# A graph network's first edge pass: TensorE's unrolled program becomes a loop of 40 batches a turn, with its table of addresses in slots of twelve

## The chip, the cores and the metric

The program runs on one core of a Trainium2 chip, in a single launch. The metric is device time in microseconds (us). The core has five engines that run their own instruction streams side by side: TensorE (PE, matrix products), VectorE (DVE), ScalarE (ACT), GpSimd (POOL, which here issues indirect DMAs) and SyncE (SP, which issues plain DMAs). They are ordered only by semaphores: a program waits until a counter has reached a value. Each engine has a sequencer, which reads the instructions in order, does the register arithmetic, loads and waits itself, and hands the rest to the engine proper. In the profile the sequencer of TensorE is "PEldq" or "PEq".

## The reference

A graph of 3125 nodes (features 128 wide, float32) and 100000 edges, sorted by target node, goes through four layers. Each is `x = x + layer(relu(layernorm(x)))`. The change is in the first, a graph convolution with normalised weights:

```python
w = jax.nn.sigmoid(edge_wt)
...
norm = dinv[row_a] * w_a * dinv[col_a]
xw = x @ W_sn
msgs = norm[:, None] * xw[row_a]
out = jax.ops.segment_sum(msgs, col_a, num_segments=N) + bias
```

So for each edge a row of 128 numbers is looked up by its source, scaled by the edge's weight, and added to the row of its target. The layers behind it (a relational one, an edge-weighted one, and a graph convolution followed by two-headed attention) are computed by stages that the change does not touch.

## The kernel before

**Stages.** The edges are first sorted into cells (a tile of 128 target nodes by a window of 256 source nodes, 25 x 13 = 325 cells), and written out as T = 1120 chunks of 128 edges. No chunk crosses a cell. `chunk_tables` makes, per chunk, integers that say where its operands lie. Then come `pass_zero` (called the first pass here), `relation_tables`, `pass_one` (the second pass), `layer2`, `gcn` and `gat`.

**The first pass** takes the 1120 chunks in 160 batches of seven (GZ = 7). In each batch the source rows of the first four chunks (QUAD = 4) are looked up by TensorE: VectorE makes one-hot matrices of the sources (L910), TensorE multiplies them with the node table (`gather`, L996, two matmuls a chunk, since a window is two tiles wide), and ScalarE copies the result out of PSUM (L885). The source rows of the other three chunks are fetched from memory by GpSimd, with one indirect DMA a chunk (L869). VectorE makes seven one-hot matrices of the targets, scaled by the edge weights (L916), and TensorE adds each chunk's product into the sums, 25 column blocks that stay in PSUM for the whole pass (`scatter`, L1002). The operands are float32, and each such matmul shows in the trace as two matmuls and two weight loads. A batch is thus 8 gathers and 7 scatters in the program, 30 matmul records in the trace.

**The order on TensorE** is written by hand: gather(b+1), the four scatters of gathered rows of batch b, a load of the plan, the three scatters of fetched rows of batch b. The waits are: gather(b+1) for VectorE's sources of b+1 (`src_ready`) and ScalarE's copy of b (`rows_out`); the scatters for `dst_ready` (VectorE), `rows_out`, and `landed` (the three DMAs). GpSimd may run four batches ahead, since `fetched` has four buffers (it waits for `summed`). VectorE's and ScalarE's buffers are double. VectorE's program for batch b is: sources of b, targets of b (these wait until the scatters of b-2 are done), and a piece of the relation weights for a later stage (L924 to L931).

**The plan.** Which columns a matmul reads or writes depends on the data. TensorE's addresses are therefore held in registers of its sequencer, which it loads from an SBUF table `plan` with one TENSOR_LOAD: 4 tile offsets for gather(b+1), and 7 column offsets for the scatters of b. A slot of the table is these 11 int32, 44 bytes. Slot b+1 holds what batch b needs. Before every matmul a small register instruction (ISA in the order of the program, FUSED_REGOPS in the trace) turns a loaded value into an address. The kernel before is unrolled over all 160 batches on TensorE, and loads two slots (22 values) in every second batch, from an address that is a constant; the load stands between the scatters of gathered and of fetched rows (L985).

The other engines' programs of this pass, and all of TensorE's second pass, are loops already. The second pass on TensorE has 7 turns of 20 batches and loads 24 values a batch, from slots of 96 bytes (L1296).

Of the kernel before, what the change touches and what calls it, by code (L numbers as in the profile page):

```python
# [7 lines left out]
I32 = mybir.dt.int32  # L8
# [24 lines left out]
T = -(-((E + CELLS * P) // P) // (4 * G)) * 4 * G  # L33
# [15 lines left out]
GZ, QUAD = 7, 4  # L49
# [47 lines left out]
def program(nc, A, out):  # L97
    with ExitStack() as ctx:
# [46 lines left out]
        with ExitStack() as passes:  # L145
            M["sorted"] = sb("sorted", [P, T, NR], F32, passes)
            M["all_nodes"] = sb("nodes", [P, 2 * NW, F], F32, passes)
            M["nodes"] = M["all_nodes"][:, 0:NT, :]
            M["dinv"] = sb("dinv", [P, NT], F32, passes)
            M["index"] = sb("index", [P, DENSE], I32, passes)  # L150
            chunk_tables(nc, A, M, D, sem)
            pass_zero(nc, A, M, D, sem)
            relation_tables(nc, M, D, sem)
            pass_one(nc, A, M, D, sem)
# [369 lines left out]
def spaces(nc, ctx, phase):  # L524

    def sb(name, shape, dt):
        return ctx.enter_context(nc.sbuf_tensor(f"{phase}_{name}", shape, dt))

    def ps(name, shape, dt):
        return ctx.enter_context(nc.psum_tensor(f"{phase}_{name}", shape, dt))  # L530
    return sb, ps


def transposes(nc, pe, h, ident, banks, done, copied, lo=0, hi=NT):

    for m in range(lo // TB, -(-hi // TB)):
        if m >= len(banks):
            pe.wait_ge(copied, m - len(banks) + 1)
        for t in range(TB * m, min(TB * m + TB, NT)):
            last = nc.tensor.transpose(banks[m % len(banks)][:, t % TB, :], h[:, t, :], ident)  # L540
        last.then_inc(done, 1)
# [253 lines left out]
def pass_zero(nc, A, M, D, sem):  # L795

    with ExitStack() as ctx:
        sb, ps = spaces(nc, ctx, "p0")
        s = lambda name: sem(f"p0_{name}")
        NB = 4  # L800
        STEPS = 2 * NB
        BATCHES = T // GZ
        assert T % (NB * GZ) == 0
        LOOPS = T // (NB * GZ)
        LEAD = 3
        plan = sb("plan", [1, BATCHES + 1, QUAD + GZ], I32)
        stage = sb("stage", [P, NB, GZ, NR], F32)
        srcs = sb("srcs", [P, NB, QUAD * P], BF16)
        oh_src = sb("oh_src", [P, 2, 2, QUAD * P], F32)
# [14 lines left out]
        tables_in, iota_done, stage_ready, src_ready, dst_ready = (  # L824
            s(n) for n in ("tables_in", "iota_done", "stage_ready", "src_ready", "dst_ready"))
        gathered, rows_out, summed = s("gathered"), s("rows_out"), s("summed")
        src_in = [s(f"src_in{b}") for b in range(NB)]
        landed = [s(f"landed{b}") for b in range(NB)]
# [5 lines left out]
        @block.sync  # L834
        def _(sp):
            def load(i, b):
                sp.dma_start(srcs[:, b, :], D["src_rows"][bass.ds(i * (NB * GZ) + b * GZ, QUAD), :].rearrange("c e -> (c e)")
                             .partition_broadcast(P)).then_inc(src_in[b], 16)

            sp.dma_start(D["nodes0"].rearrange("(t p) f -> p t f", p=P), M["nodes"][:, :, :]).then_inc(nodes_out, 16)  # L840
            for b in range(NB):
                load(0, b)
            by_batch = lambda k: D["tables"][k:k + 1, 0:T].rearrange("o (a r) -> o a r", r=GZ)
            sp.dma_start(plan[:, 0:BATCHES, 0:QUAD], by_batch(TILE)[:, :, 0:QUAD]).then_inc(tables_in, 16)
            sp.dma_start(plan[:, 1:BATCHES + 1, QUAD:QUAD + GZ], by_batch(COLUMN)).then_inc(tables_in, 16)
            sp.wait_ge(comp_clear, 1)
            sp.dma_start(wbase[:, :, :], A["L1_gnn_weight"].rearrange("b d f -> d b f")).then_inc(weights_in, 16)
            sp.dma_start(wcomp[:, 0:R * B], A["L1_gnn_w_comp"].rearrange("r b -> (r b)").partition_broadcast(P)
                         ).then_inc(weights_in, 16)
            with sp.Fori(1, LOOPS) as i:  # L850
                for b in range(NB):
                    sp.wait_ge(src_ready, i * NB + (b + 1 - NB))
                    load(i, b)
            for b in range(NB):
                sp.wait_ge(src_in[b], 16 * LOOPS)
            sp.wait_ge(nodes_out, 16)
# [123 lines left out]
        @block.tensor  # L980
        def _(pe):
            def plan_of(slot, first, last):

                flat = plan[:, :, :].rearrange("o a n -> o (a n)")
                return nc.values_load_multi_w_load_instructions(  # L985
                    flat[0:1, slot * (QUAD + GZ) + first:slot * (QUAD + GZ) + last], engines=[mybir.EngineType.PE],
                    min_val=0, max_val=(NT - 1) * F, skip_runtime_bounds_check_because=
                    "chunk_tables derives every entry from a count of cells that is between 1 and CELLS")[1]

            def gather(b, tiles):  # L990
                pe.wait_ge(src_ready, b + 1)
                if b:
                    pe.wait_ge(rows_out, b)
                for k in range(QUAD):
                    for half in range(2):
                        ins = nc.tensor.matmul(r_ps[:, k, :], oh_src[:, b % 2, half, k * P:k * P + P],  # L996
                                               table[:, bass.ds(tiles[k] + half * F, F)], start=(half == 0), stop=(half == 1))
                ins.then_inc(gathered, 1)

            def scatter(b, k, col):  # L1000
                row = rows[:, b % 2, k, :] if k < QUAD else fetched[:, b % NB, k - QUAD, :]
                return nc.tensor.matmul(sums[:, bass.ds(col, F)], od[:, b % 2, k, :], row, start=False, stop=True,  # L1002
                                        skip_group_check=True)

            pe.sem_inc(gathered, LEAD)
            for n in range(7):
                ins = nc.tensor.matmul(sums[:, 512 * n:512 * n + 512], M["zeros"][:, 0:P], M["zeros"][:, :],
                                       start=True, stop=True)
            ins.then_inc(summed, LEAD)
            pe.wait_ge(tables_in, 32)  # L1010
            gather(0, plan_of(0, 0, QUAD))
            width = QUAD + GZ
            now = plan_of(1, 0, 2 * width)
            for b in range(BATCHES):
                at = b % 2 * width
                tiles, cols = now[at:at + QUAD], now[at + QUAD:at + width]
                if b + 1 < BATCHES:
                    gather(b + 1, tiles)
                pe.wait_ge(rows_out, b + 1)
                pe.wait_ge(dst_ready, b + 1)  # L1020
                for k in range(QUAD):
                    scatter(b, k, cols[k])
                if b % 2 and b + 3 < BATCHES:
                    then = plan_of(b + 2, 0, 2 * width)
                elif b % 2 and b + 1 < BATCHES:
                    then = list(plan_of(b + 2, 0, width)) + [None] * QUAD + list(plan_of(b + 3, QUAD, width))
                pe.wait_ge(landed[b % NB], 16 * (GZ - QUAD) * (b // NB + 1))
                for k in range(QUAD, GZ):
                    ins = scatter(b, k, cols[k])
                ins.then_inc(summed, 1)  # L1030
                if b % 2:
                    now = then
            for n, (lo, hi) in enumerate(PARTS):
                pe.wait_ge(M["normed"], NORM0 + n + 1)
                transposes(nc, pe, M["h"], M["ident"][:, :], [r_ps], tr_done, tr_copied, lo, hi)
# [894 lines left out]
```

## Time and profile before

| | |
|---|---|
| median of three runs | 4545.68 us (4542.42 to 4547.07) |
| profiled execution, its own time | 4547.73 us |
| profiled execution, span of its records | 4546.0 us |
| TensorE matmuls busy | 3240.7 us (71%) |
| VectorE busy | 3095.6 us (68%) |
| GpSimd busy | 2464.2 us (54%) |
| ScalarE busy | 1247.7 us (27%) |
| mean granted TensorE clock | 0.82 of full speed |

The first pass lies between about 1250 and 2260 us of the span. The busy share of TensorE's matmuls says little by itself: their ends are modelled, and overlapping ones count once. "Idle before, issue" means that an engine stood still and the profile shows no engine that it waited for; the cause is then in its own sequencer, or in a transfer. What a row of the trace calls "PE p_sums L1002" is a scatter of the first pass, and "PE p_r_ps L996" a gather.

### The profile page before, as it was taken

What the parts mean: (1) busy time and instruction counts of PE and PEld (TensorE: products, weight loads), DVE (VectorE), ACT (ScalarE), POOL (GpSimd) and SP (SyncE); (2) the same over time, 40 slices, a digit from 0 to 9 for tenths busy, and PEclk for the clock granted to TensorE, in tenths of its full rate; (3) what the DMA queues carried; (4) which work ended last, traced back from release to release, by engine and by line L of the source; (5) the groups of instructions that cost most, each with busy time, mean ns of one, the idle gap of its engine ahead of it and who ended that gap; (6) DMA issues with size and microseconds to landing.
All of it is one profiled execution on the core that took longest, in us unless ns stands there. A gap on an engine that the chain in (4) does not pass through costs nothing. (4 is left out here: it accounts for less than half of the span.)

```text
span 4546.0 us, 77697 instructions
## 1 busy us (share of the span) xinstructions
PE 3240.7 (71%) x21200; PEld 2639.2 (58%) x21204; DVE 3095.6 (68%) x10862; ACT 1247.7 (27%) x2554; POOL 2464.2 (54%) x2243
## 2 busy tenths in 40 slices
PE   3554545444377777777698788899999889967885
PEld 2322222222277666666644667777777688957775
DVE  9888888887455555555534677788888723269996
ACT  0000000000011111111132012345667600148888
POOL 1677777777144444444301777777776200027886
PEclk9755565555678888887889999999999989989998
DMA  2000000000522222222255223455666577834432
GB/s 78 3 3 3 3 3 3 3 3 3 71 55 52 54 52 52 53 53 52 40 229 246 72 80 106 125 148 163 184 180 188 146 230 238 263 119 158 158 130 65
DMA packets 469749, 439.72 MB, mean 97 GB/s; under 512 B 160668, under 2 KB 427508, under 8 KB 465391
## 3 DMA queue, kind: packets, MB, share of 16 engines
q1 hardware_dynamic: 403951, 349.89, 25.4%
q0 software_dynamic: 65536, 86.18, 8.4%
q8 instruction: 184, 3.01, 0.3%
q14 instruction: 78, 0.64, 0.0%
HBM read 265.51 MB, written 170.34 MB: 96 GB/s over the span
## 5 line engine op out<-in xcount | busy, mean ns | idle before, releaser
L1198 POOL DMA_INDIRECT p_rows<-nodes,index x784 | 816.6, 1042 | 496.3 <-POOLq L1040 224.7
L398 POOL DMA_INDIRECT records<-stage,pos x784 | 782.5, 998 | 359.4 <-issue 237.8
L869 POOL DMA_INDIRECT p_fetched<-nodes,p_index x480 | 481.2, 1003 | 532.4 <-PE p_sums L1002 412.4
L1313 PE MATMUL p_banks<-p_one_src,p_weighted_dst 128*128 128x256 f32 x2240 | 730.5, 420 | 0.0
L506 PE MATMUL rank_ps<-oh_cell,rest 128*128 128x328 bf16 x784 | 352.2, 451 | 500.8 <-DVE lin L441 499.4
L916 DVE TENSOR_SCALAR p_one_dst<-iota_f,p_stage 128x128 f32<-128x128 f32 x1120 | 301.6, 355 | 453.3 <-PE p_sums L1002 452.3
L506 PEld LDWEIGHTS rank_ps<-oh_cell,rest 128*128 128x128 bf16 x784 | 104.4, 133 | 640.4 <-issue 571.7
L1905 POOL TENSOR_TENSOR hT<-hT,gat_cnt 128x1024 f32<-128x1024 f32 (+2 forms) x88 | 185.9, 2126 | 531.8 <-DVE hT L1803 531.7
L996 PE MATMUL p_r_ps<-nodes,p_oh_src 128*128 x2560 | 424.0, 336 | 16.7 <-DVE p_oh_src L910 16.4
L1223 DVE TENSOR_SCALAR p_one_dst<-iota_f,p_stage 128x128 f32<-128x128 f32 x1120 | 269.3, 286 | 237.0 <-PE p_banks L1318 94.1
L996 PEld LDWEIGHTS p_r_ps<-nodes,p_oh_src 128*128 128x128 f32 x2560 | 411.1, 252 | 20.6 <-issue 20.6
L1318 PEld LDWEIGHTS p_banks<-p_rows,p_weighted_dst 128*128 128x128 f32 x2240 | 341.7, 198 | 129.6 <-issue 103.7
L1318 PE MATMUL p_banks<-p_rows,p_weighted_dst 128*128 x2240 | 363.0, 286 | 61.0 <-issue 60.2
L1229 DVE TENSOR_TENSOR p_weighted_dst<-p_one_dst,p_stage 128x512 f32<-128x512 f32 x560 | 384.2, 686 | 0.0
L1002 PE MATMUL p_sums<-p_fetched,p_one_dst 128*128 128x128 f32 x960 | 183.4, 341 | 278.8 <-issue 278.8
L1310 PE MATMUL p_banks<-p_one_dst,p_one_src 128*128 128x128 bf16 x2240 | 321.7, 224 | 69.1 <-DVE p_weighted_dst L1229 57.0
L508 PE MATMUL rank_ps<-oh_cell,tri 128*128 128x328 bf16 x784 | 362.5, 464 | 0.0
L1162 ACT ACTIVATE p_cell<-p_banks 128x512 f32<-128x512 f32 x325 | 194.1, 597 | 603.1 <-PE p_banks L1313 594.6
L1226 DVE TENSOR_SCALAR p_one_src<-iota_f,p_stage 128x256 f32<-128x256 f32 x1120 | 352.2, 355 | 0.0
L1313 PEld LDWEIGHTS p_banks<-p_one_src,p_weighted_dst 128*128 128x128 f32 x2240 | 348.4, 196 | 2.2
L885 ACT ACTIVATE p_rows<-p_r_ps 128x512 f32<-128x512 f32 x160 | 95.6, 597 | 904.3 <-PE p_r_ps L996 904.3
L441 DVE CUSTOM_DVE_ANT_0 junk<-oh_cell,rank_ps 128x328 bf16<-128x328 bf16 x784 | 340.1, 486 | 2.8 <-PE rank_ps L508 2.5
(351 smaller groups left out, 5940.6 us busy)
## 6 DMA issues: line engine op xcount, KB each, us to landing
nodes<-rt_y SPq DMA_DIRECT2D x25, 2048.0 KB, 6.2
counts<-p_cell SPq DMA_DIRECT2D x325, 128.0 KB
raw<-p_cell SPq DMA_DIRECT2D x325, 128.0 KB
l_adj<-raw SPq DMA_DIRECT2D x13, 3200.0 KB, 12.2
gcn_cnt<-counts SPq DMA_DIRECT2D x12, 3200.0 KB, 12.4
gat_cnt<-counts SPq DMA_DIRECT2D x25, 1280.0 KB, 6.0
pen<-p_pen SPq DMA_DIRECT2D x325, 64.0 KB
p_srcs<-src_rows SPq DMA_DIRECT2D x160, 128.0 KB, 3.1
```

Source lines behind the costliest of these rows:

```text
L398: nc.gpsimd.indirect_dma_start(D["records"][:, :], bass.IndirectOffsetOnAxis(ap=pos[b][:, k:k + 1], axis=0), stage[:, b, k, 0:NR], None).t ...
L441: last = nc.vector.tensor_tensor_reduce(out=junk[:, k, :], in0=oh[:, q % NG, k, :], in1=acc[k][:, :], scale=1.0, scalar=0.0, op0=ALU.mult, ...
L506: nc.tensor.matmul(acc[k][:, :], M["rest"][0:P, 0:P], oh[:, (q - 1) % NG, k, :], start=False, stop=True, skip_group_check=True)
L508: last = nc.tensor.matmul(acc[k][:, :], M["tri"][0:P, 0:P], oh[:, q % NG, k, :], start=False, stop=True, skip_group_check=True)
L869: nc.gpsimd.indirect_dma_start(fetched[:, n % NB, k, :], None, D["nodes0"][:, :], bass.IndirectOffsetOnAxis(ap=index[:, at:at + 1], axis=0 ...
L996: ins = nc.tensor.matmul(r_ps[:, k, :], oh_src[:, b % 2, half, k * P:k * P + P], table[:, bass.ds(tiles[k] + half * F, F)], start=(half == ...
L1198: nc.gpsimd.indirect_dma_start(rows[:, k % RING, :], None, D["nodes1"][:, :], bass.IndirectOffsetOnAxis(ap=M["index"][:, k:k + 1], axis=0) ...
L1226: nc.vector.tensor_scalar(os[:, j, k, :], M["iota_f"][:, :], f(k, S_LOC), None, ALU.is_equal)
L1229: nc.vector.tensor_tensor(weighted[:, j, :, :, :], bcast(od[:, j, :, :].unsqueeze(2), [P, 2, 2, P]), bcast(both.unsqueeze(3), [P, 2, 2, P] ...
L1310: nc.tensor.matmul(banks[:, bass.ds(slots[k] + (SUMS + half * P), P)], short(os[:, j, k, half * P:half * P + P]), short(od[:, j, k, :]), s ...
L1313: nc.tensor.matmul(banks[:, bass.ds(slots[k] + (SUMS + W), W)], weighted[:, j, k, 0, :], os[:, j, k, :], start=False, stop=True, skip_grou ...
L1318: nc.tensor.matmul(banks[:, bass.ds(sums[k], F)], weighted[:, j, k, 1, :], rows_flat[:, bass.ds(at[k] * (F // 64), F)], start=False, stop= ...
```

## The change

TensorE's program of the first pass becomes a loop of three turns of 40 batches, and a fourth turn of 40 written out. The semaphore values that it waits for are now the turn's number times a constant plus the old value, so they are held in registers inside the loop. The plan is loaded once per batch, 11 values, from an address that moves with the loop; before it was 22 values in every second batch, from a constant address. A slot of the plan grows from 11 to 12 int32, that is from 44 to 48 bytes; the twelfth is never read. Matmuls, their order, and all other engines' programs are unchanged.

```diff
--- before.py
+++ after.py
@@ -800,10 +800,12 @@
         NB = 4
         STEPS = 2 * NB
         BATCHES = T // GZ
-        assert T % (NB * GZ) == 0
+        SPAN = 40
+        assert T % (NB * GZ) == 0 and BATCHES % SPAN == 0 and SPAN % NB == 0
         LOOPS = T // (NB * GZ)
         LEAD = 3
-        plan = sb("plan", [1, BATCHES + 1, QUAD + GZ], I32)
+        WIDE = QUAD + GZ + 1
+        plan = sb("plan", [1, BATCHES + 1, WIDE], I32)
         stage = sb("stage", [P, NB, GZ, NR], F32)
         srcs = sb("srcs", [P, NB, QUAD * P], BF16)
         oh_src = sb("oh_src", [P, 2, 2, QUAD * P], F32)
@@ -983,14 +985,14 @@
 
                 flat = plan[:, :, :].rearrange("o a n -> o (a n)")
                 return nc.values_load_multi_w_load_instructions(
-                    flat[0:1, slot * (QUAD + GZ) + first:slot * (QUAD + GZ) + last], engines=[mybir.EngineType.PE],
+                    flat[0:1, bass.ds(slot * WIDE + first, last - first)], engines=[mybir.EngineType.PE],
                     min_val=0, max_val=(NT - 1) * F, skip_runtime_bounds_check_because=
                     "chunk_tables derives every entry from a count of cells that is between 1 and CELLS")[1]
 
-            def gather(b, tiles):
-                pe.wait_ge(src_ready, b + 1)
-                if b:
-                    pe.wait_ge(rows_out, b)
+            def gather(i, b, tiles):
+                pe.wait_ge(src_ready, i * SPAN + (b + 1))
+                if not (isinstance(i, int) and i == 0 and b == 0):
+                    pe.wait_ge(rows_out, i * SPAN + b)
                 for k in range(QUAD):
                     for half in range(2):
                         ins = nc.tensor.matmul(r_ps[:, k, :], oh_src[:, b % 2, half, k * P:k * P + P],
@@ -1001,6 +1003,25 @@
                 row = rows[:, b % 2, k, :] if k < QUAD else fetched[:, b % NB, k - QUAD, :]
                 return nc.tensor.matmul(sums[:, bass.ds(col, F)], od[:, b % 2, k, :], row, start=False, stop=True,
                                         skip_group_check=True)
+
+            def body(i, last):
+                now = plan_of(i * SPAN + 1, 0, QUAD + GZ)
+                for b in range(SPAN):
+                    tiles, cols = now[0:QUAD], now[QUAD:QUAD + GZ]
+                    if not (last and b == SPAN - 1):
+                        gather(i, b + 1, tiles)
+                    pe.wait_ge(rows_out, i * SPAN + (b + 1))
+                    pe.wait_ge(dst_ready, i * SPAN + (b + 1))
+                    for k in range(QUAD):
+                        scatter(b, k, cols[k])
+                    if b + 2 < SPAN or b + 1 < SPAN and not last:
+                        now = plan_of(i * SPAN + (b + 2), 0, QUAD + GZ)
+                    elif b + 1 < SPAN:
+                        now = [None] * QUAD + list(plan_of(i * SPAN + (b + 2), QUAD, QUAD + GZ))
+                    pe.wait_ge(landed[b % NB], i * (16 * (GZ - QUAD) * SPAN // NB) + (16 * (GZ - QUAD) * (b // NB + 1)))
+                    for k in range(QUAD, GZ):
+                        ins = scatter(b, k, cols[k])
+                    ins.then_inc(summed, 1)
 
             pe.sem_inc(gathered, LEAD)
             for n in range(7):
@@ -1008,28 +1029,10 @@
                                        start=True, stop=True)
             ins.then_inc(summed, LEAD)
             pe.wait_ge(tables_in, 32)
-            gather(0, plan_of(0, 0, QUAD))
-            width = QUAD + GZ
-            now = plan_of(1, 0, 2 * width)
-            for b in range(BATCHES):
-                at = b % 2 * width
-                tiles, cols = now[at:at + QUAD], now[at + QUAD:at + width]
-                if b + 1 < BATCHES:
-                    gather(b + 1, tiles)
-                pe.wait_ge(rows_out, b + 1)
-                pe.wait_ge(dst_ready, b + 1)
-                for k in range(QUAD):
-                    scatter(b, k, cols[k])
-                if b % 2 and b + 3 < BATCHES:
-                    then = plan_of(b + 2, 0, 2 * width)
-                elif b % 2 and b + 1 < BATCHES:
-                    then = list(plan_of(b + 2, 0, width)) + [None] * QUAD + list(plan_of(b + 3, QUAD, width))
-                pe.wait_ge(landed[b % NB], 16 * (GZ - QUAD) * (b // NB + 1))
-                for k in range(QUAD, GZ):
-                    ins = scatter(b, k, cols[k])
-                ins.then_inc(summed, 1)
-                if b % 2:
-                    now = then
+            gather(0, 0, plan_of(0, 0, QUAD))
+            with pe.Fori(0, BATCHES // SPAN - 1) as i:
+                body(i, False)
+            body(BATCHES // SPAN - 1, True)
             for n, (lo, hi) in enumerate(PARTS):
                 pe.wait_ge(M["normed"], NORM0 + n + 1)
                 transposes(nc, pe, M["h"], M["ident"][:, :], [r_ps], tr_done, tr_copied, lo, hi)
```

The first place is the load of the plan on TensorE, in the second batch of the pass. Before, the load of 22 values stands between the scatters of gathered rows (`p_rows`) and those of fetched rows (`p_fetched`), and ISA is the register work of an address:

```order
L1002 MATMUL p_sums<-p_rows,p_one_dst 128x128
L1002 ISA
L1002 MATMUL p_sums<-p_rows,p_one_dst 128x128
L985 TENSOR_LOAD p_plan
L1002 ISA [waits p0_landed1]
L1002 MATMUL p_sums<-p_fetched,p_one_dst 128x128
L1002 ISA
L1002 MATMUL p_sums<-p_fetched,p_one_dst 128x128
L1002 ISA
L1002 MATMUL p_sums<-p_fetched,p_one_dst 128x128
L996 ISA [waits p0_rows_out,p0_src_ready]
```

Behind this one the next load comes two batches later. In the changed program the same place reads:

```order
L1004 MATMUL p_sums<-p_rows,p_one_dst 128x128
L1004 ISA
L1004 MATMUL p_sums<-p_rows,p_one_dst 128x128
L987 ISA
L987 TENSOR_LOAD p_plan
L1004 ISA [waits p0_landed1]
L1004 MATMUL p_sums<-p_fetched,p_one_dst 128x128
L1004 ISA
L1004 MATMUL p_sums<-p_fetched,p_one_dst 128x128
L1004 ISA
L1004 MATMUL p_sums<-p_fetched,p_one_dst 128x128
L993 REGISTER_ALU
```

One register instruction for the load's address stands ahead of it, and one for the waited value (REGISTER_ALU) ahead of the next gather. Such a load stands in every batch. Before, the next batch (its scatters wait for `landed2`) has none:

```order
L1002 MATMUL p_sums<-p_rows,p_one_dst 128x128
L1002 ISA
L1002 MATMUL p_sums<-p_rows,p_one_dst 128x128
L1002 ISA
L1002 MATMUL p_sums<-p_rows,p_one_dst 128x128
L1002 ISA [waits p0_landed2]
L1002 MATMUL p_sums<-p_fetched,p_one_dst 128x128
L1002 ISA
```

The second place is the end of a turn of the new loop on TensorE, behind the last scatter of its fortieth batch, and what follows once the third turn is over:

```order
L1004 MATMUL p_sums<-p_fetched,p_one_dst 128x128
L1004 ISA
L1004 MATMUL p_sums<-p_fetched,p_one_dst 128x128
L1033 REGISTER_ALU
L1033 COMPARE_AND_BRANCH
L987 TENSOR_LOAD p_plan
L998 ISA [waits p0_rows_out,p0_src_ready]
L998 MATMUL p_r_ps<-nodes,p_oh_src 128x128
```

A counter and a branch come in; if the branch is taken, it leads back to the loop's first register instruction and the load of the turn's first slot. In the turn that is written out the addresses are constants again.

## Rows read from the trace of the kernel before

**Rows 1.** View by windows (span, length, busy per engine, clock, DMA): first and second pass.
```profile
1260.00:2260.00 1000.00, 718.55 (x4769) 700.95 (x4768) 530.69 (x1767) 116.41 (x314) 467.85 (x469) 0.81 0.24 52
2490.00:3620.00 1130.00, 999.95 (x6680) 827.96 (x6681) 895.61 (x2934) 521.07 (x1057) 804.19 (x771) 0.96 0.51 140
```

**Rows 2.** One line's instructions (min/median/max ns, first to last start): the scatters of gathered rows.
```profile
L1002 PE MATMUL p_sums<-p_rows,p_one_dst x1280: 274/275/421, 1260.0 to 2259.1; 128*128 128x128 f32 x183
```

**Rows 3.** Timeline of TensorE (start, length, group, idle before): around one stop.
```profile
1703.19 0.83 PE L1002 MATMUL p_sums<-p_fetched,p_one_dst 128*128 128x128 f32 x6
1703.86 1.95 PE L996 MATMUL p_r_ps<-nodes,p_oh_src 128*128 x16
1705.65 1.06 PE L1002 MATMUL p_sums<-p_rows,p_one_dst 128*128 128x128 f32 x8
1710.25 1.65 PE L1002 MATMUL p_sums<-p_fetched,p_one_dst 128*128 128x128 f32 x6 [3.55 <-issue]
```

**Rows 4.** Line of the plan load: one load in the stop's window, then the 78 middle ones.
```profile
L985 PEldq TENSOR_LOAD <-p_plan x1: 5203/5203/5203, 1704.9 to 1704.9; - x1
...
L985 PEldq TENSOR_LOAD <-p_plan x78: 5197/5204/5227, 1263.3 to 2237.2; - x78
```

**Rows 5.** View of waits, first pass: who waited for whom, total us, times, longest.
```profile
PE p_sums L1002 <- issue: 278.8, 79, 4.0
```

**Rows 6.** Lines of other loads: 4 values; 11; 11 and 7; 24; DVE's 4.
```profile
L985 PEldq TENSOR_LOAD <-p_plan x1: 521/521/521, 1246.2 to 1246.2; - x1
...
L985 PEldq TENSOR_LOAD <-p_plan x1: 2633/2633/2633, 2250.3 to 2250.3; - x1
...
L985 PEldq TENSOR_LOAD <-p_plan x2: 1072/1852/2633, 2250.3 to 2253.0; - x2
...
L1296 PEldq TENSOR_LOAD <-p_plan x140: 1613/1899/2598, 2487.4 to 3614.5; - x140
...
L1234 DVEq TENSOR_LOAD <-p_turn_of x140: 340/346/687, 2483.8 to 3613.9; - x140
```

**Rows 7.** Lines of the sequencer's register work: gathers, scatters, and one separate wait.
```profile
L996 PEldq FUSED_REGOPS  x8: 37/44/51, 1698.6 to 1699.4; - x8
...
L1002 PEldq FUSED_REGOPS  x5: 37/37/37, 1699.7 to 1700.1; - x5
...
L1020 PEldq EVENT_SEMAPHORE  x3: 51/51/51, 1699.6 to 1711.8; - x3
```

**Rows 8.** Timeline of GpSimd, one batch; then the line of the second pass's fetches.
```profile
1704.81 1.01 POOL L869 DMA_INDIRECT p_fetched<-nodes,p_index  x1 [1.41 <-PE p_sums L1002]
1706.12 0.95 POOL L869 DMA_INDIRECT p_fetched<-nodes,p_index  x1 [0.30 <-issue]
1707.38 0.95 POOL L869 DMA_INDIRECT p_fetched<-nodes,p_index  x1 [0.30 <-issue]
...
L1198 POOL DMA_INDIRECT p_rows<-nodes,index x784: 951/956/2197, 2473.8 to 3561.0; - x196
```

**Rows 9.** Timeline of VectorE: first and last step of two batches.
```profile
1699.16 1.89 DVE L916 TENSOR_SCALAR p_one_dst<-iota_f,p_stage 128x128 f32<-128x128 f32 x7 [4.05 <-PE p_sums L1002]
1702.34 0.94 DVE L910 TENSOR_SCALAR p_oh_src<-p_srcs,p_iota_p 128x512 f32<-128x512 bf16 x2
...
1704.13 1.88 DVE L916 TENSOR_SCALAR p_one_dst<-iota_f,p_stage 128x128 f32<-128x128 f32 x7 [0.85 <-PE p_sums L1002]
1706.34 0.98 DVE L910 TENSOR_SCALAR p_oh_src<-p_srcs,p_iota_p 128x512 f32<-128x512 bf16 x2
```

**Rows 10.** Line of the second pass's loop on TensorE: its branch.
```profile
L1301 PEldq COMPARE_BRANCH  x7: 76/3736/4307, 2678.9 to 3623.0; - x7
```

**Rows 11.** Timelines of TensorE: the pass's start, and matmuls at the lower clock.
```profile
1249.87 3.78 PE L996 MATMUL p_r_ps<-nodes,p_oh_src 128*128 x16 [11.33 <-DVE p_oh_src L910]
1256.40 3.78 PE L996 MATMUL p_r_ps<-nodes,p_oh_src 128*128 x16 [2.75 <-DVE p_oh_src L910]
...
1699.27 2.98 PE L996 MATMUL p_r_ps<-nodes,p_oh_src 128*128 x13
```

## The prediction

> **What bounds the kernel now.** I looked at the windows of the two passes first, then at the waits inside the first pass, then at the timelines of single engines there, and last at the sequencers' own rows. The change touches the stretch from about 1250 to 2260 us, and only TensorE's program in it. There no engine is full: TensorE is busy for 72% of the time, VectorE 53%, GpSimd 47%, and the clock is 0.81 of full speed on average. The second pass, built alike but with TensorE in a loop, keeps TensorE busy for 88% at a clock of 0.96 [rows 1]. The scatters run from 1260.0 to 2259.1 us; less 0.8 us for the last batch's own eight matmuls, 159 steps of a batch take 998 us, or 6.28 us each [rows 2].
>
> What TensorE must do in a batch is far less. At full clock its matmul records follow each other in 0.112 us (sixteen start between 1703.86 and 1705.65), so thirty take 3.36 us [rows 3]. The rest is a stop: in every second batch TensorE stands still for about 3.6 us ahead of the scatters of fetched rows, put down to "issue"; 79 such stops sum to 279 us [rows 3, 5]. The trace says what the sequencer does meanwhile. The plan load starts at 1704.9, lasts 5.203 us and ends at 1710.1, and the first matmul behind it starts at 1710.25. All 78 loads in the middle take 5.2 us [rows 3, 4]. The sequencer was 1.8 us ahead of the matmuls when it came to the load (they ended at 1706.71), and that much of the load was covered; 3.55 us were not.
>
> The stop costs twice. Matmuls behind it run at the lower of the two clock levels, 1.2 GHz: thirteen starts span 2.98 us less one extra step, 0.213 us each, where 0.112 us is the step at 2.4 GHz [rows 11]. And all others wait for TensorE: VectorE and GpSimd wait for its scatters [rows 8, 9].
>
> **What a load costs.** This is what the change turns on. By the code and the loads' durations:
> - 22 values from a 44-byte slot with an odd number: 5.20 us, 0.237 us a value [rows 4]
> - 11 values from such a slot: 2.63 us, 0.239 us a value [rows 6]
> - 7 values from an address that is a multiple of 16 bytes: 1.07 us [rows 6]
> - 4 values: 0.52 us for the pass's first, 0.35 us on VectorE, where 140 are the same [rows 6]
> - 24 values from 96-byte slots: 1.61 to 2.60 us, median 1.90, 0.079 us a value [rows 6]
>
> An odd slot of 44 bytes starts at an address that is no multiple of 8 or 16. One reading fits all five: from an address that is a multiple of 16 bytes, four values come in one access of about 0.25 us, and what is left over, or is not so placed, comes one by one at 0.237. So 24 are six accesses, 7 are one and three, 22 are twenty-two. Slots of 48 bytes are such multiples, each of them. Eleven values are then two fours and three singles, five accesses: 0.35 + 0.25 + 3 x 0.237 = 1.31 us. The nearest rows from both sides are 1.07 (7 values) and 1.61 to 1.90 (24); with no help from the place it would be 2.63. I take 1.35.
>
> The Trainium skill (Runtime: NRT & Kernel Launch, Instruction fetch mechanics) gives about 200 ns per register for such loads, "even for bulk". The 22-value load agrees (237 ns), the 24-value load does not (79 ns). By the page eleven values would be an estimated 2.2 us, and the batch would be bound by the sequencer, between my forecast and the second case below.
>
> **The change, part by part.**
>
> *TensorE's sequencer.* Gathers are issued in 0.12 us each, scatters in 0.1 to 0.115; with two separate waits of some 0.1 us a batch takes it 8 x 0.12 + 7 x 0.115 + 0.2 = 2.0 us [rows 7]. The loop adds two register instructions per batch and the load's address; a register instruction fills 0.1 to 0.13 us, so +0.25. With the load it needs 2.0 + 0.25 + 1.35 = 3.6 us. That is above TensorE's 3.36 but below what follows, and a load of 1.35 us lies within the 1.8 us of work that the sequencer has queued when it is not held up.
>
> *What is late next: GpSimd.* Three fetches a batch, starting 1.31, 1.26 and 1.3 us apart: 3.9 us [rows 8]. It cannot go faster however early its buffers come free.
>
> *What is late next: the round through VectorE.* Targets of b wait for the scatters of b-2, then come the relation work and the sources of b+1, then gather(b+1) and scatter(b). VectorE needs from 1699.16 to 1703.28 for the longest of its four kinds of batch and from 1704.13 to 1707.32 for the shortest, 3.65 us in the middle [rows 9]. Add 0.1 us to start it (1704.02 to 1704.13) and 0.2 to hand over, 3.36 us of matmuls, 0.2 for the last one's end, and 0.3 for the load: the sequencer starts this round without a lead, has won about 1.1 us when it reaches the load, and 1.35 does not fit under that. It sums to 7.8 us for two batches, 3.9 us each.
>
> So two limits stand at 3.9 us. They will get in each other's way. The second pass shows how much: its 784 fetches take 1087.2 us, 1.388 each, where 1.26 is the step without a wait; three at that rate are 4.16 us [rows 8]. I take 4.15 us a batch. Bounds: 3.85 below (GpSimd alone), 4.4 above.
>
> 159 x (6.28 - 4.15) = 339 us saved.
>
> *The clock.* It is inside the 4.15: with TensorE busy for 3.36 of 4.15 us, and gaps of some tenths instead of 3.6 us, I expect it near the second pass's 0.96.
>
> *The loop's branch.* In the second pass a taken branch costs 3.4 to 4.3 us, the last, not taken, 0.08 [rows 10]. Here two are taken: at most 7.5 us. TensorE's queue covers 1.8 us of each, and GpSimd goes on fetching meanwhile, but VectorE does not. I take +5. A page speaks against the change here: the Trainium skill (Runtime: NRT & Kernel Launch, Instruction fetch mechanics) says that a taken branch out of the fetched window forces a fetch before execution goes on. The second pass's branches agree in kind, and their 3.7 us is what I use.
>
> *The start.* Today the first large load runs from 1250.9, and gather(1) starts at 1256.40 though it is free after 1253.7 [rows 11]. A load of 1.35 us gives back 2.5 us.
>
> *At nothing:* the wider plan is written by the same two small transfers before the pass. The constant addresses of the last turn save some 0.25 us of sequencer time a batch, under GpSimd's limit. Later stages are shifted, not changed.
>
> Sum, against the profiled execution's own 4547.7 us: - 339 - 2.5 + 5 = 4211 us. The median of the runs is 2 us lower: 4209, say 4210.
>
> **Rivals.**
>
> *Loads are paid by the value.* If place and padding do nothing, eleven values cost 2.63 us, and the sequencer needs 2.0 + 0.25 + 2.63 = 4.9 us, with hold-ups 4.95. The odd and the large loads of this pass speak for it, the 24-value loads against it. 159 x 1.33 = 211 saved: 4337 us.
>
> *The clock stays low half of the time.* A load per batch makes a gap in every batch, and a clock that fell at each would need (3.36 + 30 x 0.213) / 2 = 4.9 us a batch, about 4330 us. Against it: the second pass has one load a batch, gaps too, and 0.96.
>
> *Slower than before.* The same mechanism at full strength: if the gap in every batch holds TensorE at 1.2 GHz for the whole pass, thirty matmuls take 6.39 us, 0.11 more than now, with the load covered: 159 x 0.11 + 5 - 2.5 = +20 us, 4566 us. It decides from the point where no batch is left at 2.4 GHz; today each stop of 3.6 us is followed by a return to it.
>
> *The stop is not the load.* If TensorE waited for the fetched rows (landed) and the load only stood beside it, nothing would change: 4546 us. But only every second batch stops, and each has its DMAs; the matmuls start 0.15 us after the load's end.
>
> **Chances.** Forecast (3.85 to 4.4 us a batch) 0.70; paid by the value 0.15; half the clock 0.09; slower 0.03; no change 0.03. A measurement of this kernel tells about 0.2% from no change. So faster 0.94, same 0.02, slower 0.04. The likeliest case alone runs from 4160 to 4255; the range has to take in the second and third case as well: 4160 to 4340.
>
> **What would show it.** In the profile after: TENSOR_LOAD rows of the first pass at about 1.3 us and constant; no "issue" idle of 3.6 us ahead of the scatters of fetched rows; 4.15 us from batch to batch; GpSimd's fetches nearly without waits for scatters; the clock above 0.9 in the stretch; two branches of some 3.7 us. Loads of 2.6 us would show the second case, and a clock near 0.65 with short loads the third. The prediction fails if a batch takes over 4.5 us while the loads are short, since then a limit that I have not seen has come up.

## The result

The changed kernel takes 4185.34 us (median of four runs, 4177.77 to 4195.2) against 4545.35 us; the ratio is 0.921, with a 95% interval of 0.9188 to 0.9232. Its profiled execution took 4195.2 us with a span of 4193.5. Forecast were 4210 us in a range of 4160 to 4340, and 4160 to 4255 for the likeliest case alone. The profiled execution is the slowest of the four.

### The profile page after: what moved, and what is told of

Its sections match the earlier page's. It is cut to its first block and busy times, and to the rows that moved or that the text cites. A ratio compares the mean times of both kernels' runs of the same rounds, so it can differ in the third digit from the quotient of the medians.

```text
span 4193.5 us, 78053 instructions
## 1 busy us (share of the span) xinstructions
PE 3108.5 (74%) x21200; PEld 2490.7 (59%) x21204; DVE 3097.8 (74%) x10862; ACT 1248.0 (30%) x2554; POOL 2464.6 (59%) x2243
## 5 line engine op out<-in xcount | busy, mean ns | idle before, releaser
L998 PE MATMUL p_r_ps<-nodes,p_oh_src 128*128 x2560 | 325.3, 281 | 43.4 <-DVE p_oh_src L912 41.9
L998 PEld LDWEIGHTS p_r_ps<-nodes,p_oh_src 128*128 128x128 f32 x2560 | 303.0, 194 | 55.0 <-issue 54.2
L1313 PEld LDWEIGHTS p_banks<-p_one_dst,p_one_src 128*128 128x128 bf16 x2240 | 224.9, 100 | 175.9 <-issue 87.4
L378 ACT ACTIVATE stage<-edge 128x104 f32 (+1 forms) x98 | 28.0, 289 | 977.4 <-DMA records<-stage,pos 971.2
```

The costliest lines, as they stand in the source:

```text
L1313: nc.tensor.matmul(banks[:, bass.ds(slots[k] + (SUMS + half * P), P)], short(os[:, j, k, half * P:half * P + P]), short(od[:, j, k, :]), s ...
```

## The profile after

The loads of the plan and the scatters of gathered rows (min/median/max ns, first to last start), against [rows 4] and [rows 2]:

```profile
L987 PEldq TENSOR_LOAD <-p_plan x161: 525/1318/1355, 1248.4 to 1899.4; - x161
...
L1004 PE MATMUL p_sums<-p_rows,p_one_dst x1280: 275/275/421, 1258.8 to 1902.3; 128*128 128x128 f32 x183
```

A load of eleven values takes 1.318 us. The scatters run from 1258.8 to 1902.3 us; less the last batch's own 0.8 us, that is 642.7 us for 159 steps, 4.04 each where it was 6.28. The span is 352.5 us shorter and this one stretch 355.6: all of the gain is here, and the rest of the program together takes 3 us longer.

The windows of the first and of the second pass, against [rows 1]:

```profile
1260.00:1900.00 640.00, 586.76 (x4732) 550.64 (x4733) 530.50 (x1766) 115.05 (x311) 466.53 (x471) 0.99 0.40 81
2133.00:3263.00 1130.00, 994.31 (x6658) 821.45 (x6656) 893.33 (x2923) 521.25 (x1057) 808.71 (x771) 0.96 0.52 140
```

Nearly all of the pass's matmul records (4732, before 4769 in 1000 us) now lie in 640 us, TensorE is busy for 92% of them, and the clock is at 0.99. The second pass reads as before. Of the pass's 4800 matmul records, 1615 start while the granted clock is at its lower level before, and 59 now. Their lengths alone do not tell this: 1616 last over 0.35 us before and 283 now, but most of the 283 stand alone, one or two in a batch, at full clock (it is 1.00 from 1427.4 to 1587.6 us). With [rows 3, 5] the old pass can be added up: 4800 steps of 0.112 us are 538, 1615 of them 0.101 us longer are 163, the stops are 279; together 980 of 998 us. Of the 356 us that went, the stops made 279 and the clock 157 (1556 records by 0.101 us), and the difference, about 80, came back as smaller waits, the single slow records and the two branches.

The timeline of TensorE now (start, length, group, idle before and releaser), against [rows 3]:

```profile
1499.70 2.05 PE L998 MATMUL p_r_ps<-nodes,p_oh_src 128*128 x16 [0.39 <-DVE p_oh_src L912]
1501.58 1.06 PE L1004 MATMUL p_sums<-p_rows,p_one_dst 128*128 128x128 f32 x8
1502.86 0.93 PE L1004 MATMUL p_sums<-p_fetched,p_one_dst 128*128 128x128 f32 x6 [0.22 <-issue]
1503.63 1.95 PE L998 MATMUL p_r_ps<-nodes,p_oh_src 128*128 x16
1505.41 1.06 PE L1004 MATMUL p_sums<-p_rows,p_one_dst 128*128 128x128 f32 x8
1506.58 0.93 PE L1004 MATMUL p_sums<-p_fetched,p_one_dst 128*128 128x128 f32 x6
1507.36 2.05 PE L998 MATMUL p_r_ps<-nodes,p_oh_src 128*128 x16
```

The scatters of gathered rows end at 1502.64, those of fetched rows start at 1502.86: of the 3.55 us are 0.2 left, or nothing, as behind 1505.41. What remains stands ahead of the gathers, and is for VectorE. The waits of the pass (who for whom, total us, times, longest) confirm it, against [rows 5]:

```profile
DVE p_one_dst L918 <- PE p_sums L1004: 93.6, 114, 7.1
POOL p_fetched L871 <- issue: 134.3, 433, 0.7
POOL p_fetched L871 <- PE p_sums L1004: 37.1, 42, 6.8
PE p_r_ps L998 <- DVE p_oh_src L912: 30.6, 43, 4.2
PE p_sums L1004 <- issue: 14.6, 66, 0.3
```

Before, the waits of VectorE and of GpSimd for the scatters were:

```profile
DVE p_one_dst L916 <- PE p_sums L1002: 452.3, 143, 6.7
POOL p_fetched L869 <- PE p_sums L1002: 412.4, 134, 4.9
```

TensorE's own 279 us of "issue" are 14.6, and VectorE and GpSimd, which waited for its scatters for 452 and 412 us, now do so for 94 and 37.

The branch of the new loop, against [rows 10], and the timeline around the first taken one:

```profile
L1033 PEldq COMPARE_BRANCH  x3: 76/3752/3976, 1415.9 to 1746.9; - x3
...
1416.67 0.83 PE L1004 MATMUL p_sums<-p_fetched,p_one_dst 128*128 128x128 f32 x6
1421.60 3.78 PE L998 MATMUL p_r_ps<-nodes,p_oh_src 128*128 x16 [4.09 <-DVE p_oh_src L912]
1425.17 1.91 PE L1004 MATMUL p_sums<-p_rows,p_one_dst 128*128 128x128 f32 x8
1427.79 1.95 PE L998 MATMUL p_r_ps<-nodes,p_oh_src 128*128 x16
```

It stands at 1415.9 and takes 3.75 us. TensorE is idle for 4.09, and the gathers behind it take 3.78 us in place of 1.95: they run at the lower clock. From this batch's scatters to the next it is 9.4 us, where a batch of that place in VectorE's loop takes 3.7 to 3.9. A taken branch costs about 5.6 us here.

## The experiments

All are edits of the changed kernel but the first, which edits the kernel before. A step is, as above, the time between the first and the last scatter of gathered rows, less 0.8 us, by 159. Medians are compared by their ratio to the kernel before on the same chip.

**Only the padding (e1).** The unrolled kernel with slots of twelve values:

```diff
-        plan = sb("plan", [1, BATCHES + 1, QUAD + GZ], I32)
+        WIDE = QUAD + GZ + 1
+        plan = sb("plan", [1, BATCHES + 1, WIDE], I32)
...
+            sp.dma_start(plan[:, 1:BATCHES + 1, QUAD + GZ:WIDE], by_batch(COLUMN)[:, :, 0:1]).then_inc(tables_in, 16)
...
-            width = QUAD + GZ
+            width = WIDE
```

Expected:

> The kernel before, unrolled, with only the slot of the plan widened from 11 to 12 values: loads of 24 values in every second batch from slots of 48 bytes. (The twelfth value is filled with a copy of a column offset by one more small transfer ahead of the pass; it is loaded and not used.) Theory (a load costs about 0.25 us per access, and an access takes four values where the address is a multiple of 16 bytes): the load falls from 5.2 to 1.6 to 1.9 us, nearly all under the 1.8 us of queued work; a batch takes 3.9 to 4.1 us and the kernel 4175 to 4195 us, all of the gain without the loop. Rival (the loop, or the address that moves, makes the load cheap): loads of 5.2 to 5.7 us, a batch of 6.3 us and about 4545 us.

Measured: 4195.52 us, ratio 0.9224 (0.9204 to 0.9243). Its loads and scatters:

```profile
L987 PEldq TENSOR_LOAD <-p_plan x82: 521/1618/1634, 1248.3 to 1899.3; - x82
...
L1004 PE MATMUL p_sums<-p_rows,p_one_dst x1280: 274/275/276, 1257.7 to 1905.0; 128*128 128x128 f32 x183
```

Two values more are loaded, and the load falls from 5.20 to 1.62 us. The step is 4.07 us, and the time is half a microsecond above the 4175 to 4195 that I had expected. The padding alone gives the whole gain; on top of it the loop and the load in every batch add nothing.

**The loop without the padding (e2).**

```diff
-        WIDE = QUAD + GZ + 1
+        WIDE = QUAD + GZ
```

> The changed kernel with slots of 11 values (44 bytes), nothing else. Theory: every fourth slot begins at a multiple of 16 bytes, so one load in four takes 1.32 us and three take 2.63 us; the sequencer then needs about 2.25 + 2.63 = 4.9 us in three batches of four, 4.65 us on average; the pass grows by 159 x 0.6 = 95 us and the kernel takes about 4280 us (4250 to 4310). Rival (loop or moving address is what helps): loads stay at 1.3 us and the time at 4185 us. Rival (paid by the value whatever the place): loads of 1.3 us too, since nothing of the count changes.

Measured: 4334.55 us, ratio 0.9531 (0.9511 to 0.9551). All loads of the pass, and two neighbouring ones in a window:

```profile
L987 PEldq TENSOR_LOAD <-p_plan x161: 525/2634/2669, 1246.4 to 2041.2; - x161
...
L987 PEldq TENSOR_LOAD <-p_plan x2: 1323/1981/2639, 1508.4 to 1513.0; - x2
```

Loads of eleven values take either 2.64 or 1.32 us; their mean over the pass is 2.30, which is three of the one to one of the other. The address decides. Every second slot of 44 bytes starts at a multiple of 8, but only every fourth, at a multiple of 16, loads in 1.32 us. The scatters, one stop in the timeline, and a window:

```profile
L1004 PE MATMUL p_sums<-p_rows,p_one_dst x1280: 274/275/422, 1258.0 to 2044.1; 128*128 128x128 f32 x183
...
1506.22 0.93 PE L1004 MATMUL p_sums<-p_fetched,p_one_dst 128*128 128x128 f32 x6 [1.46 <-issue]
...
1460.00:1650.00 190.00, 142.73 (x1156) 133.83 (x1155) 126.94 (x428) 28.66 (x78) 113.21 (x114) 0.99 0.31 65
```

The step is 4.94 us, more than the 4.65 that I had expected, and the time lies outside my 4250 to 4310: batches with a long load take 4.9 to 5.2 us, not 4.9, and the batch whose load is short still takes 4.6, as it is VectorE's longest; the two branches add 0.07. A batch of 5.04 us less its load of 2.64 leaves 2.4 us for the sequencer's other work, where my sum had 2.25. That it also stands at its waits is my reading of this; no run shows it. TensorE stands still for 1.4 to 1.5 us in three batches of four, and the granted clock is 0.99 all the same.

Without the padding this kernel is still 4.7% faster than the one before, which has no padding either. The likely reason is the one load in every batch: each stop is shorter, and one load in four is short. Whether the loop has a part in it is not shown, since no run writes out one load a batch from such slots.

**Written out, one load a batch (e3).**

```diff
-        SPAN = 40
+        SPAN = BATCHES
...
-            with pe.Fori(0, BATCHES // SPAN - 1) as i:
-                body(i, False)
-            body(BATCHES // SPAN - 1, True)
+            body(0, True)
```

> The changed kernel without the loop: all 160 batches written out, one load of 11 values per batch from a constant address, slots of 48 bytes. Theory: loads of 1.32 us, and the two taken branches (3.75 us each) and a register instruction or two per batch are gone: 5 to 12 us faster than the loop, 4173 to 4182 us. Rival (the branches are wholly absorbed by GpSimd's lead): the same as the changed kernel within 3 us.

Measured: 4177.0 us, ratio 0.918 (0.9158 to 0.9201). Loads of 1.317 us, and a step of 3.92 us:

```profile
L987 PEldq TENSOR_LOAD <-p_plan x161: 524/1317/1337, 1252.5 to 1885.3; - x161
...
L1004 PE MATMUL p_sums<-p_rows,p_one_dst x1280: 274/275/421, 1264.3 to 1888.2; 128*128 128x128 f32 x183
```

From its first to its last scatter the pass is 19.6 us shorter than the loop's. Two branches of 5.6 us are 11. With e9 below the rest can be divided: its loop keeps the register instructions for the moving address and the moving wait values, and its branches are cheap. Its pass is 14.0 us shorter than that of the changed kernel and 5.6 us longer than this one, so 14 went with the two dear branches, and 5.6 with the register instructions and the six cheap branches. These are single traces; the intervals of the medians overlap.

**Twelve values a load (e4).** The loop, with loads of the whole slot (and one more small transfer ahead of the pass, as in e1, to fill the twelfth value):

```diff
-                now = plan_of(i * SPAN + 1, 0, QUAD + GZ)
+                now = plan_of(i * SPAN + 1, 0, WIDE)
...
-                        now = plan_of(i * SPAN + (b + 2), 0, QUAD + GZ)
+                        now = plan_of(i * SPAN + (b + 2), 0, WIDE)
```

> The changed kernel with loads of all twelve values of a slot (the twelfth filled by one more small transfer and not used). Theory: three accesses of four values, 0.35 + 2 x 0.25 = 0.85 us, although one value more is loaded. The sequencer has 0.45 us more per batch: the gaps ahead of the scatters of fetched rows (62 us in all in the changed kernel) mostly go, but GpSimd's three fetches (3.8 us) and VectorE's round stand, so a batch goes from 4.04 to about 3.95 us: 4165 to 4180 us. Rival (paid by the value): a load of 1.32 x 12 / 11 = 1.44 us and no gain.

Measured: 4177.11 us, ratio 0.9179 (0.9156 to 0.9202).

```profile
L988 PEldq TENSOR_LOAD <-p_plan x161: 522/849/1069, 1252.7 to 1879.6; - x161
...
L1005 PE MATMUL p_sums<-p_rows,p_one_dst x1280: 275/275/421, 1262.4 to 1884.1; 128*128 128x128 f32 x183
```

Twelve values take 0.85 us, eleven 1.32. The step is 3.91 us although the branches are still there.

**What limits the pass now: VectorE's relation work ahead of it (e5), a fetch less (e6), both and twelve values (e7).** In e5:

```diff
-                    if not last:
-                        relation_weights(i, 2 * b)
-                        relation_weights(i, 2 * b + 1)
-                if not last:
-                    relation_weights(i, B)
...
             v.wait_ge(weights_in, 32)
+            with v.Fori(0, LOOPS - 1) as i:
+                for step in range(B + 1):
+                    relation_weights(i, step)
             with v.Fori(0, LOOPS - 1) as i:
                 body(i, False)
```

> The changed kernel with VectorE's relation weights, which are spread over the batches of the pass, all computed ahead of the pass (the pass starts some 100 us or more later; only the step from batch to batch is read). Theory (every fourth step of 4.5 us is VectorE's round with the longest relation piece and its loop's turn): the 4.5 us steps shrink to 3.8 or so, and the mean step falls from 4.04 to 3.85 us, where GpSimd's three fetches hold it. Rival (the 4.5 us steps come from GpSimd or from TensorE's load): the pattern 3.8, 3.8, 4.5, 3.8 stays.

In e6 the third chunk of fetched rows takes the second's:

```diff
-                for k in range(GZ - QUAD):
+                for k in range(GZ - QUAD - 1):
...
-                row = rows[:, b % 2, k, :] if k < QUAD else fetched[:, b % NB, k - QUAD, :]
+                row = rows[:, b % 2, k, :] if k < QUAD else fetched[:, b % NB, min(k - QUAD, 1), :]
...
-                    pe.wait_ge(landed[b % NB], i * (16 * (GZ - QUAD) * SPAN // NB) + (16 * (GZ - QUAD) * (b // NB + 1)))
+                    pe.wait_ge(landed[b % NB], i * (16 * (GZ - QUAD - 1) * SPAN // NB) + (16 * (GZ - QUAD - 1) * (b // NB + 1)))
```

> The changed kernel with two fetches a batch in place of three: the third chunk's rows are not fetched, and the second chunk's are used twice. Theory (VectorE's round and TensorE's sequencer hold the step as much as GpSimd does): the step stays at 3.9 to 4.0 us, with GpSimd waiting over 1 us per batch. Rival (GpSimd alone is the limit now): the step falls to 3.6 us or less, TensorE's own.

> Both together, and loads of twelve values: relation weights ahead of the pass, two fetches a batch (the third chunk uses the second's rows), the plan in three accesses. Theory: TensorE's thirty matmul steps of 0.112 us are what is left, 3.36 us, with small hand-overs 3.4 to 3.5 us a batch. Rival (a limit not seen so far, as the handing of buffers between ScalarE, VectorE and TensorE): 3.7 us or more.

The scatters of e5, of e6 and of e7, one fence each:

```profile
L1002 PE MATMUL p_sums<-p_rows,p_one_dst x1280: 275/275/421, 1388.2 to 2033.6; 128*128 128x128 f32 x183
```

```profile
L1004 PE MATMUL p_sums<-p_rows,p_one_dst x1280: 274/275/422, 1251.9 to 1892.6; 128*128 128x128 f32 x183
```

```profile
L1003 PE MATMUL p_sums<-p_rows,p_one_dst x1280: 274/275/422, 1386.8 to 1929.7; 128*128 128x128 f32 x183
```

The steps are 4.05, 4.02 and 3.41 us. Either alone changes nothing; both together, with loads of twelve values, take 0.6 us off, of which those loads alone had given 0.14 (e4). There were two limits at the same height, as the prediction had it, and a third just under them. It shows in the median time from one batch's scatters to the next, by the batch's place in VectorE's turn of four:

| | first | second | third | fourth |
|---|---|---|---|---|
| changed kernel | 3.83 | 3.83 | 4.54 | 3.77 |
| two fetches (e6) | 3.83 | 3.83 | 4.57 | 3.76 |
| twelve values (e4) | 3.83 | 3.40 | 4.57 | 3.35 |
| no relation work (e5) | 3.78 | 3.73 | 3.72 | 3.71 |

The third batch is VectorE's longest. The second and fourth fall to TensorE's own 3.36 us once the load is short: in the changed kernel TensorE's sequencer holds them, at 3.8 us where I had it at 3.6 and out of the way. Fewer fetches change none of the four. What two fetches and no relation work give with loads of eleven values no run shows. The kernels' times, 4326 us and 4212 us with the relation work ahead and 4177 us for e6, are one run each and say little beside that.

How each holds alone is in the waits. Of e5, and of e6 below it:

```profile
PE p_sums L1002 <- DMA p_fetched<-nodes,p_index: 49.8, 56, 3.0
...
1454.53 1.06 PE L1002 MATMUL p_sums<-p_rows,p_one_dst 128*128 128x128 f32 x8
1457.45 0.93 PE L1002 MATMUL p_sums<-p_fetched,p_one_dst 128*128 128x128 f32 x6 [1.87 <-DMA p_fetched<-nodes,p_index]
```

```profile
POOL p_fetched L871 <- PE p_sums L1004: 266.3, 154, 8.3
PE p_r_ps L998 <- DVE p_oh_src L912: 30.0, 42, 4.2
```

In e5 VectorE is out of the way, the 4.5 us steps at every fourth batch are gone, and TensorE waits instead for fetched rows to land, 49.8 us in 56 batches, one of them for 1.87 us at 1457.45. My mean of 3.85 us for it was too low: GpSimd's fetches there follow each other in 1.37 us on average, not in 1.28. In e6 GpSimd waits for 266 us and the step is what it was.

**The branch: turns of 20 (e9) and of 32 (e11).**

```diff
-        SPAN = 40
+        SPAN = 20
```

> The changed kernel with turns of 20 batches (seven in the loop and one written out): six taken branches instead of two. In the changed kernel the batch with a taken branch takes 9.4 us where the others take 3.9, so a branch costs 5.5 us with what it loses in clock behind it. Theory: four more cost 22 us: about 4207 us. Rival (a shorter body branches cheaper, since less lies between the branch and its target): less than 8 us more, about 4190 us.

Measured: 4167.62 us, ratio 0.9187 (0.9168 to 0.9206), against 0.921 for the changed kernel: no slower, and far from the 4207 us that I expected. The branch (seven, of which six are taken):

```profile
L1033 PEldq COMPARE_BRANCH  x7: 76/207/208, 1329.3 to 1807.6; - x7
```

It takes 0.207 us where it took 3.75. My rival was right that a shorter turn branches cheaper, but its 4190 us, like my theory's 4207, was too high. The scatters give a step of 3.95 us:

```profile
L1004 PE MATMUL p_sums<-p_rows,p_one_dst x1280: 274/275/348, 1253.5 to 1883.0; 128*128 128x128 f32 x183
```

> The changed kernel with turns of 32 batches (four in the loop, so three are taken, and one written out), to see where the branch becomes costly: 667 instructions a turn (20 batches) cost 0.2 us, 1331 (40 batches) 3.8 us. Theory (a turn must fit what TensorE's sequencer holds of the program): either 0.2 us at about 1066 instructions, which puts the edge between 1066 and 1331, or 3.7 us, which puts it between 667 and 1066. Rival (the cost grows with the length that is jumped over): about 2 to 3 us.

```profile
L1033 PEldq COMPARE_BRANCH  x4: 79/4272/4889, 1377.0 to 1778.6; - x4
```

With 32 batches a turn it is 3.9 to 4.9 us again; the run took 4191.94 us. Counted in the program, a matmul once, a turn of 667 instructions branches for 0.2 us, turns of 1066 and some 1330 for about 4, as the second pass's with 1402 does [rows 10]. The edge lies between 667 and 1066, and the cost does not grow with the jump.

What the long branch waits for stands among the DMA packets. The queue q8 brings instructions; its rows of the profile pages of the changed kernel, of e11 and of e9:

```profile
q8 instruction: 188, 3.08, 0.3%
...
q8 instruction: 197, 3.23, 0.3%
...
q8 instruction: 148, 2.42, 0.2%
```

In the changed kernel a packet of 16 KiB starts about every 13 us all through the pass, and behind the branch at 1415.9 two start at 1417.0 and 1420.3. In e9 none starts between 1325.0, late in the first turn, and 1817.6, behind the last branch: all later turns run from what has been brought in already. So a branch of 3.6 to 4.9 us goes with instructions that must be brought in again, and one of 0.2 us with a turn that is still there. One packet in 13 us makes a turn of 80 us in e9 some six packets, by estimate.

**The versions that beat both (e8, e10).** e8 is e3 and e4 together, all written out with twelve values a load. e10 is the loop with turns of 20 and twelve values.

> The version that the runs point to: all 160 batches written out, one load a batch of twelve values from slots of 48 bytes. The two variants that it joins have steps of 3.92 us (written out, eleven values) and 3.91 us (loop, twelve values). Theory (with either one TensorE's sequencer is out of the way, and what is left is GpSimd's three fetches and VectorE's longest batch): no more than 3.85 to 3.9 us a step, 4165 to 4178 us, no clear gain on either. Rival (their gains add up): 3.78 us a step, 4155 us.

> Turns of 20 batches, whose taken branches cost 0.2 us each, with loads of twelve values. Theory (GpSimd's fetches are the limit once the load is short): the step is that of the written-out program with twelve values, 3.89 us, and the time the same within 8 us: 4157 to 4172 us. Rival (the loop's register instructions still cost): 3.95 us as with turns of 20 and eleven values, 4170 us or more.

Measured: e8 4163.38 us, ratio 0.9175 (0.9162 to 0.9187), and e10 4161.3 us, ratio 0.9174 (0.9161 to 0.9187), five runs each. Both beat the changed kernel (0.9188 to 0.9232), if narrowly; between them is no difference. The scatters of e8, and the scatters and branches of e10:

```profile
L1005 PE MATMUL p_sums<-p_rows,p_one_dst x1280: 274/275/421, 1252.3 to 1871.4; 128*128 128x128 f32 x183
...
L1005 PE MATMUL p_sums<-p_rows,p_one_dst x1280: 275/275/275, 1253.5 to 1875.5; 128*128 128x128 f32 x183
...
L1034 PEldq COMPARE_BRANCH  x7: 76/208/208, 1325.7 to 1797.7; - x7
```

The steps of e10 are 3.91 us, those of e8 3.89. GpSimd's fetches take 3.96 us per batch in both (1.32 each) and hardly wait: it is the limit, as expected. None of e10's scatters of gathered rows is longer than 0.275 us, so none of them ran at the lower clock.

## Why the prediction was right

*What a load costs.* 1.31 us were worked out for eleven values from an aligned slot, 1.318 were measured. The reading (an access of about 0.25 us brings four values from a multiple of 16 bytes, and one value otherwise) now also has e1 (24 values, 1.62 us), e2 (2.64 and 1.32 us for the same count at different places) and e4 (12 values, 0.85 us, less than 11). The rival that loads are paid by the value is out. The figure of about 200 ns per register "even for bulk" (the Trainium skill, Runtime: NRT & Kernel Launch, Instruction fetch mechanics) stands there for budgeting the register loads that the runtime adds, and I carried it over to these loads from SBUF. No run here shows the runtime's loads; for these ones the figure does not hold: odd places take 237 ns a value, e4 takes 71.

*The step.* Forecast 4.15 us, measured 4.04 with the branches in it, and 3.97 without (11 us by 159). The two limits at one height were right: with the fetches out of the way the step is 4.02 (e6), with the relation work out of the way 4.05 (e5). The toll for their meeting was mis-sized: 0.25 us taken from the second pass, and 0.02 by e6. Part of the rest, 0.05, is the sequencer, which I had at 3.6 us and under the others: it takes 3.8 and holds every second batch, as e4 shows. So I put 0.25 where 0.07 was needed, and that is 29 us too much.

*The branch.* Forecast +5 for both, measured +11 by the timeline and 14 by the trace of e9: I had TensorE's queue and GpSimd cover part, but the sequencer's 3.75 us came out in full and pulled the clock down behind it. The price was not needed, as e9 shows; I had taken the second pass's price as a property of a branch, and it is one of a long turn.

*The start.* Forecast -2.5 us. From the first gather to the first scatter of gathered rows it was 10.1 us [rows 2, 11], and is 6.6 (1252.2 to 1258.8): -3.5. In e9, whose start is the same program, it is 8.3, so that the size came so near is in part luck.

*The clock.* 0.99 against the expected 0.96. The rivals in which a gap per batch keeps it down are out: gaps of 0.2 to 0.9 us did not lower it, only the 4 us behind a branch did, and in e2 not even 1.4 to 1.5 us in three batches of four (0.99).

*The sum.* 4547.7 - 355.6 - 3.5 = 4188.6, and the profiled execution took 4195.2. The remaining 7 us lie outside the pass: it began 2.3 us later, and the later stages took some 4 us more, of which nothing here says why; runs of one kernel lie up to 17 us apart. The median of the runs, 4185.34, is 10 us under the profiled one and 24 under the forecast of 4209.

## What to carry to other kernels

A table that a sequencer reads into registers wants slots that are multiples of 16 bytes, and loads of whole fours, even if a value is loaded for nothing; look for a load row whose time is the number of values times 0.24 us. When a stop goes, find every limit that stands near the next height: here removing one of two gave nothing, and both, with a shorter load, gave 0.6 us of 4. A loop costs nearly nothing if its turn is short enough, so measure the branch at two lengths before unrolling or lengthening.

## What the runs showed of the hardware

- A load of a sequencer from SBUF, from places that are multiples of 16 bytes: 0.35 us for four values on VectorE (TensorE's only one took 0.52), on TensorE 0.85 for twelve and 1.62 for twenty-four; 0.237 to 0.24 us a value from others (11: 2.64, 22: 5.20). In the second pass twenty-four take 1.61 to 2.60 us [rows 6]; no run shows what lengthens them there.
- A taken branch on TensorE: 0.207 us with 667 instructions a turn, 3.9 to 4.9 with 1066, 3.6 to 4.6 with some 1330 (the changed kernel, e2 and e4 to e7). Behind each cheap one no packet of the instruction queue q8 starts, behind each dear one the first starts after 1 to 2 us and another 3 to 5 us later.
- All 80 stops of 3.2 to 4.2 us in the kernel before and in the changed one are followed by matmuls at 1.2 GHz, 0.213 us a step for 0.112. The length of a stop does not settle it alone: four of 1.9 to 2.0 us in e5 are followed by them too, one of 3.4 us in e4 is not. With 1.4 to 1.5 us of idle time in three batches of four (e2) the granted clock stayed at 0.99.
